# A two-layer recurrence: the input's part of each step copied into PSUM by VectorE instead of multiplied in by TensorE

**Trace summary.** One profiled execution on the slowest core, in us unless ns is written; L12 is line 12 of the kernel. 1 busy time (PEld: TensorE's weight loads), 2 busy tenths in 40 slices (PEclk: granted clock), 3 DMA queues, 4 the chain that ended last, 5 costly groups with the idle time before them and its releaser, 6 DMA issues.

```text
span 562.2 us, 98496 instructions
## 1 busy us (share of the span) xinstructions
PE 531.3 (95%) x45536; PEld 494.5 (88%) x45536; DVE 353.9 (63%) x2669; ACT 341.7 (61%) x1811; POOL 58.6 (10%) x263
## 2 busy tenths in 40 slices
PE   7679999999999999999999999999999999999997
PEld 3568989999899999999999999989999999989997
DVE  5246666666666666666666666666666666666665
ACT  2236666666666666666666666666666666666665
POOL 2001110111111111111011111011101111011100
PEclk9669999999999999999999999999999999999999
DMA  8100000000000000000000000000000000000000
GB/s 300 50 11 10 12 16 12 11 14 15 8 15 15 10 13 14 13 10 15 13 10 15 15 8 14 15 12 11 15 12 10 15 15 9 14 15 10 12 15 10
DMA packets 29177, 11.60 MB, mean 21 GB/s; under 512 B 28208, under 2 KB 28480, under 8 KB 28736
## 3 DMA queue, kind: packets, MB, share of 16 engines
q1 hardware_dynamic: 28824, 11.06, 7.3%
q10 hardware_dynamic: 296, 0.01, 0.0%
HBM read 6.86 MB, written 2.10 MB: 16 GB/s over the span
## 4 chain that ended last, share of the span: by engine, by line
PE 80%; DVE 9%; issue 6%; ACT 3%; DMA 1%; DVEq 0%; SPq 0%; ACTq 0%
PE gate_acc L417 55%; PE rnn_acc L382 13%; PE x_acc L382 11%; DVE terms L305 5%; DVE bank L310 3%; ACT gates L239 2%; DVE lstm_h L319 1%; DMA lstm_b_parts<-b_split 1%; DMA lstm_b<-lstm_b_dram 0%; DVE rnn_turned L284 0%; DVEq L304 0%; SPq L154 0%; DVE lstm_b L345 0%; ACT rnn_h L234 0%; DVE x_sums L299 0%
## 5 line engine op out<-in xcount | busy, mean ns | idle before, releaser
L417 PE MATMUL gate_acc<-lstm_h,lstm_wh 128*32 128x8 f32 x32768 | 338.9, 179 | 21.8 <-DVE lstm_h L319 15.7
L417 PEld LDWEIGHTS gate_acc<-lstm_h,lstm_wh 128*32 128x32 f32 x32768 | 318.4, 109 | 29.1 <-DVE lstm_h L319 22.2
L305 DVE SCALAR_TENSOR_TENSOR terms<-gates 128x16 f32<-128x16 f32 x512 | 88.7, 173 | 172.4 <-ACT gates L239 171.6
L234 ACT ACTIVATE rnn_h<-rnn_turned,rnn_b 128x8 f32<-128x8 f32 x528 | 112.6, 264 | 66.6 <-DVE rnn_turned L284 65.9
L239 ACT ACTIVATE gates<-gate_acc 128x24 f32<-128x24 f32 x512 | 97.9, 191 | 84.5 <-PE gate_acc L417 70.8
L417 PEld LDWEIGHTS gate_acc<-x_sums,identity 128*32 128x32 f32 x6168 | 96.7, 112 | 21.8 <-issue 0.9
L382 PE MATMUL rnn_acc<-rnn_wh,rnn_h 128*8 128x64 f32 (+3 forms) x4224 | 112.8, 223 | 2.9 <-issue 1.5
L204 POOL TENSOR_TENSOR x<-x_down,rnn_h 128x16 f32<-128x16 f32 x256 | 57.0, 223 | 484.6 <-ACT rnn_h L234 466.8
L249 ACT ACTIVATE bank<-bank 128x8 f32<-128x8 f32 x512 | 82.9, 162 | 37.1 <-DVE bank L310 3.4
L310 DVE SCALAR_TENSOR_TENSOR bank<-terms 128x8 f32<-128x8 f32 x512 | 89.5, 175 | 18.1 <-DVE terms L305 0.6
L417 PE MATMUL gate_acc<-x_sums,identity 128*32 128x24 f32 (+1 forms) x6168 | 99.3, 189 | 0.8 <-DVE x_sums L299 0.8
(11 more groups left out here) (29 smaller groups left out, 48.1 us busy)
## 6 DMA issues: line engine op xcount, KB each, us to landing
x_mm<-x_dram SPq DMA_DIRECT2D x65, 32.0 KB, 1.7
x_mm<-x SPq DMA_DIRECT2D x64, 32.0 KB, 1.7
y_dram<-y_down SPq DMA_DIRECT2D x64, 32.0 KB
x_down<-x_dram SPq DMA_DIRECT2D x1, 1888.0 KB, 8.2
lstm_wx<-lstm_wx_dram SPq DMA_DIRECT2D x1, 1024.0 KB, 5.4
lstm_wh<-lstm_wh_dram SPq DMA_DIRECT2D x1, 1024.0 KB, 7.8
rnn_wx<-rnn_wx_dram SPq DMA_DIRECT2D x1, 256.0 KB, 2.9
rnn_wh<-rnn_wh_dram SPq DMA_DIRECT2D x1, 256.0 KB, 3.1
```

What stands on the lines that cost most here:

```text
L234: nc.scalar.activation(rnn_h[:, (s + 1) % PHASES, k, cols(p + 1)], z[:, k, cols(p)], TANH, bias=rnn_b[:, k:k + 1]).then_inc(rnn_h_ready[k], 1)
L305: nc.vector.scalar_tensor_tensor(out=terms[k][:], in0=gates[k][:, 0:2], scalar=1.0, in1=gates[k][:, 2:4], op0=ALU.add, op1=ALU.mult).then_ ...
L417: last = nc.tensor.matmul(gate_acc[b][LANES * j:LANES * j + LANES, columns], stationary(j), moving, start=start, stop=True, skip_group_che ...
```

**Timings so far.**

- time, median of 3 runs: 566.12 us (565.29 to 567.1)
- the profiled execution: 563.9 us, span 562.2 us
- mean granted TensorE clock: 0.981
- busy: PE, PEld, DVE, ACT, POOL: 531.3, 494.5, 353.9, 341.7, 58.6 us
- the chain that ended last: PE 80%, DVE 9%, issue 6%, ACT 3%
- PE `gate_acc<-lstm_h,lstm_wh`: x32768, 338.9 us busy, mean 179 ns
- PE `gate_acc<-x_sums,identity`: x6168, 99.3 us busy, mean 189 ns
- DVE `terms<-gates`: x512, 88.7 us busy, mean 173 ns
- DVE `x_sums<-x_acc`: x65, 28.8 us busy, mean 443 ns
- ACT `tanh_o<-gate_acc`: x256, 47.3 us busy, mean 185 ns

**Computes.**

```python
def _L0_cond_ref(x, h0, Wx, Wh, b):        # x [8, 256, 256], h0 [8, 256]
    xW = einsum('ntd,dh->nth', x, Wx) + b
    h_t = tanh(h_{t-1} @ Wh + xW_t)
def _L1_cond_ref(x, h0, Wx, Wh, b):        # Wx, Wh [256, 1024]
    xz = einsum('ntd,dk->ntk', x, Wx) + b
    ai, af, ao, ag = split(xz_t + h_{t-1} @ Wh, 4)
    c_t = sigmoid(af) * c_{t-1} + sigmoid(ai) * tanh(ag)
    h_t = sigmoid(ao) * tanh(c_t)
x = x + _L0_cond_ref(x, cond_1024, ...)
x = x + _L1_cond_ref(x, cond_1024, ...)
```

**Change tried.** VectorE copies the step's columns of `x_sums` into the PSUM banks (`put_ifg` for both i, f, g banks, in the order between the second `make_terms` and the second `make_c`; `put_o` behind `make_h`), and TensorE's products add to them; the products with the identity are gone. Once, at the start, `set_bits` writes zeros through TensorE. The o sums lie in a bank for each half, with a tanh each. TensorE does five blocks of half 0 before it waits for half 1 of `lstm_h` (six before), then half 1 of the first bank, then the sixth block. The bias of the first recurrence is added by TensorE once a group, so that its tanh is one instruction; `lstm_bias` moves from phase 1 to phase 0; `rnn_turned` moves to SBUF; `lstm_h` has two buffers; some waits change their order. The diff, cut to its core:

```diff
-IFG0, IFG1, OUT = range(3)
-BLOCKS = (IFG, IFG, HALVES)
-FIRST = (0, IFG, 2 * IFG)
+IFG0, IFG1, OUT0, OUT1 = range(4)
+BLOCKS = (IFG, IFG, 1, 1)
+FIRST = (0, IFG, 2 * IFG, 2 * IFG + 1)
...
+EARLY = 2
+BIASES = GATES * F + F
...
-        lstm_h = sbuf("lstm_h", [128, HALVES, BATCH])
+        lstm_h = sbuf("lstm_h", [128, RING, HALVES, BATCH])
...
-        gate_acc = [psum(f"gate_acc{b}") for b in range(len(BLOCKS))]
+        gate_acc = ctx.enter_context(nc.psum_tensor("gate_acc", [128, len(BLOCKS), 512], fp32))
...
-        rnn_z = psum("rnn_turned")[:, 0:F]
+        rnn_z = sbuf("rnn_turned", [128, F])[:]
...
             def rnn_tanh(s):
                 p = s % PHASES
+
+                act.wait_ge(rnn_z_turned, s + 1)
                 if s >= PHASES:
 
                     act.wait_ge(x1_ready, min(s - PHASES + 1, T))
-                act.wait_ge(rnn_z_turned, s + 1)
-                z = rnn_z.rearrange("q (k c) -> q k c", c=LANES)
-                for k in range(HALVES):
-                    nc.scalar.activation(rnn_h[:, (s + 1) % PHASES, k, cols(p + 1)], z[:, k, cols(p)], TANH,
-                                         bias=rnn_b[:, k:k + 1]).then_inc(rnn_h_ready[k], 1)
+                z = rnn_z.rearrange("q (k c) -> q k c", c=LANES)[:, :, cols(p)]
+                if s >= LEAD:
+                    nc.scalar.activation(rnn_h[:, (s + 1) % PHASES, :, cols(p + 1)], z, TANH).then_inc(rnn_h_ready, 1)
+                else:
+                    for k in range(HALVES):
+                        last = nc.scalar.activation(rnn_h[:, (s + 1) % PHASES, k, cols(p + 1)], z[:, k], TANH,
+                                                    bias=rnn_b[:, k:k + 1])
+                    last.then_inc(rnn_h_ready, 1)
 
...
-            def out_tanh(t):
-                act.wait_ge(o_sums_ready, t + 1)
-                nc.scalar.activation(tanh_o[:], gate_acc[OUT][:, 0:HALVES * BATCH], TANH, scale=SUM_SCALE) \
-                    .then_inc(tanh_o_ready, 1)
+            def out_tanh(k, t):
+                act.wait_ge(o_sums_ready[k], t + 1)
+                nc.scalar.activation(tanh_o[:, k], gate_acc[:, OUT0 + k, 0:BATCH], TANH, scale=SUM_SCALE)
 
...
                 gate_tanh(0, t)
                 gate_tanh(1, t)
-                out_tanh(t)
+                out_tanh(0, t)
                 c_tanh(0, t)
+                out_tanh(1, t)
                 c_tanh(1, t)
                 rnn_tanh(t + LEAD)
 
...
+            def put_ifg(t):
+
+                dve.wait_ge(x_sums_ready, t // PHASES + 1)
+                part = x_sums[:, 0:2 * IFG * LANES].rearrange("q (k n c) -> q k n c", k=HALVES, c=LANES)
+                return nc.vector.tensor_copy(gate_acc[:, IFG0:IFG0 + HALVES, 0:IFG * BATCH]
+                                             .rearrange("q k (n c) -> q k n c", c=BATCH), part[:, :, :, cols(t)])
+
+            def put_o(t):
+
+                dve.wait_ge(x_sums_ready, t // PHASES + 1)
+                part = x_sums[:, 2 * IFG * LANES:].rearrange("q (k c) -> q k c", c=LANES)
+                nc.vector.tensor_copy(gate_acc[:, OUT0:OUT0 + HALVES, 0:BATCH], part[:, :, cols(t)]) \
+                    .then_inc(o_put, 1)
+
             def make_terms(k, t):
+                dve.wait_ge(gates_ready[k], t + 1)
                 if t > 0:
                     dve.wait_ge(c_kept[k], t)
-                dve.wait_ge(gates_ready[k], t + 1)
...
                     turn_x_sums(0)
+                    dve.wait_ge(bits_set, 1)
+                    put_ifg(0).then_inc(ifg_put, 1)
+                    put_o(0)
             for t in range(T):
-                if t % PHASES == PHASES - 1:
+                if t % PHASES == PHASES - 1 and t + 1 < T:
                     turn_x_sums(t // PHASES + 1)
                 make_terms(0, t)
                 make_c(0, t)
                 make_terms(1, t)
+                if t + 1 < T:
+                    put_ifg(t + 1)
                 make_c(1, t)
                 make_h(0, t)
-                rnn_turn(t + LEAD)
+                if t % PHASES > 0:
+                    rnn_turn(t + LEAD)
                 make_h(1, t)
+                if t % PHASES == 0:
+                    rnn_turn(t + LEAD)
+                if t + 1 < T:
+                    put_o(t + 1)
                 for k in range(HALVES):
                     update(k, gates[k][:, IFG]).then_inc(c_kept[k], 1)
                 make_y(t)
...
             def rnn_step(s_reg, s, group_x=None):
                 p = s % PHASES
                 if group_x is not None:
                     if s > 0:
                         pe.wait_ge(rnn_z_turned, s_reg)
-                    rnn_input(group_x)
+                    if s >= LEAD:
+                        rnn_bias()
+                    rnn_input(group_x, start=s < LEAD)
+                pe.wait_ge(rnn_h_ready, s_reg + 1)
                 for k in range(HALVES):
-                    pe.wait_ge(rnn_h_ready[k], s_reg + 1)
                     last = turned(rnn_acc, rnn_h[:, p, k, 0:BATCH * (p + 1)],
                                   lambda j: rnn_wh[:, k, F * j:F * j + F])
                 last.then_inc(rnn_z_ready, 1)
 
...
-            def upright(b, columns, stationary, moving, start=False):
-
+            def lstm_product(p, k, b, i):
+
+                n = FIRST[b] + i
                 for j in range(TILES):
-                    last = nc.tensor.matmul(gate_acc[b][LANES * j:LANES * j + LANES, columns], stationary(j), moving,
-                                            start=start, stop=True, skip_group_check=True,
+                    last = nc.tensor.matmul(gate_acc[LANES * j:LANES * j + LANES, b, BATCH * i:BATCH * i + BATCH],
+                                            lstm_wh[:, k, j, LANES * n:LANES * n + LANES], lstm_h[:, p % RING, k],
+                                            start=False, stop=True, skip_group_check=True,
                                             tile_position=(0, LANES * j))
                 return last
 
-            def add_x_sums(b, p):
-                part = x_sums[:].rearrange("q (n c) -> q n c", c=LANES)[:, FIRST[b]:FIRST[b] + BLOCKS[b], cols(p)]
-                return upright(b, slice(0, BLOCKS[b] * BATCH), lambda j: identity[:, LANES * j:LANES * j + LANES],
-                               part, start=True)
-
-            def lstm_product(k, b):
-                for i in range(BLOCKS[b]):
-                    first = LANES * (FIRST[b] + i)
-                    last = upright(b, slice(BATCH * i, BATCH * i + BATCH),
-                                   lambda j: lstm_wh[:, k, j, first:first + LANES], lstm_h[:, k])
+            def lstm_products(p, k, b, first, end):
+                for i in range(first, end):
+                    last = lstm_product(p, k, b, i)
                 return last
 
-            def lstm_step(t):
+            def set_bits():
+                for b in range(len(BLOCKS)):
+                    for j in range(TILES):
+                        last = nc.tensor.matmul(gate_acc[LANES * j:LANES * j + LANES, b, 0:BLOCKS[b] * BATCH],
+                                                idle[:, 0:LANES], idle[:, 0:BLOCKS[b] * BATCH],
+                                                start=True, stop=True, skip_group_check=True,
+                                                tile_position=(0, LANES * j))
+                last.then_inc(bits_set, 1)
+
+            def lstm_step(t, p):
                 pe.wait_ge(lstm_h_ready[0], t + 1)
-                lstm_product(0, IFG0)
-                lstm_product(0, IFG1)
+                lstm_products(p, 0, IFG0, 0, IFG)
+                lstm_products(p, 0, IFG1, 0, EARLY)
 
                 pe.wait_ge(lstm_h_ready[1], t + 1)
-                lstm_product(1, IFG0).then_inc(gate_sums_ready[0], 1)
-                lstm_product(1, IFG1).then_inc(gate_sums_ready[1], 1)
-                lstm_product(0, OUT)
-                lstm_product(1, OUT).then_inc(o_sums_ready, 1)
-
-            def next_sums(t, p):
-                for k in range(HALVES):
-                    pe.wait_ge(gates_ready[k], t + 1)
-                    add_x_sums(k, p + 1)
-                pe.wait_ge(tanh_o_ready, t + 1)
-                add_x_sums(OUT, p + 1).then_inc(x_sums_added, 1)
+                lstm_products(p, 1, IFG0, 0, IFG).then_inc(gate_sums_ready[0], 1)
+                lstm_products(p, 0, IFG1, EARLY, IFG)
+                lstm_products(p, 1, IFG1, 0, IFG).then_inc(gate_sums_ready[1], 1)
+
+                pe.wait_ge(o_put, t + 1)
+                for half in range(HALVES):
+                    lstm_product(p, 0, OUT0 + half, 0)
+                    lstm_product(p, 1, OUT0 + half, 0).then_inc(o_sums_ready[half], 1)
 
             def group(g):
                 for p in range(PHASES):
                     t = g * PHASES + p
-                    lstm_step(t)
+                    lstm_step(t, p)
                     if p == 0:
                         pe.wait_ge(x_mm_loaded, g * 16 + 16)
```

(102 more changed lines are left out.)

**Forecast.** TensorE's work and the loop through half 0 were taken to bound a step of about 2.07 us. With the loop cut from 2.08 to 2.00, 0.07 us of 256 steps saves about 18 us, giving 548 us (536 to 561).

**Effect.** The kernel now needs 10.2% less time.

The kernel after the change takes 508.47 us (median, 507.38 to 508.6), beside 565.76 us for the one before: a ratio of 0.898, with a 95% interval of 0.8959 to 0.9.

A forecast was written before the change was run, and what follows sets the result against it.

The forecast's parts named there:

- the loop through half 0 of the state: In phase 3, lstm_h of half 0, TensorE's products, gate tanh, then lstm_h again: 1.18 + 0.90 = 2.08 us a step.
- Two limits of almost the same length: TensorE's products and the loop through half 0 were both said to bound a step of about 2.07 us.
- TensorE stops being the limit: Without the identity's products, TensorE needs about 2.0 us in phase 0, less in the other phases; the loop stays the limit.
- Of the loop, only the order of the blocks is shortened: The first gate tanh waits for 64 instead of 72 instructions, about 0.08 us less, leaving 2.00 us a step.
- the 0.34 us from lstm_h of half 0 to TensorE's start: In phase 3, lstm_h starts at 302.52 and TensorE's products at 302.86, within the loop's 1.18 us.
- 0.08 us for eight instructions fewer ahead of the first gate tanh: TensorE's 128 instructions a step take 1.28 us; waiting for 64 instead of 72 was to save about 0.08 us.
- TensorE's phase 0 at about 2.0 us: TensorE's remaining work: 1.28 us of lstm_wh, 0.61 of the first recurrence, 0.1 to 0.2 for two biases.
- The first copy fits into VectorE's gap: On VectorE, the first copy fits mostly into 0.21 us between the second terms and the cell of half 1.
- the second is off the path: On VectorE, the second copy lies after lstm_h and was to add nothing to the loop.
- The slower ending: First copy delays half 1's cell and lstm_h by some 0.17 us: 2.17 us a step, about 590 us; chance 0.09.

**Why the forecast of 18 us fell short of the measured 57.**

The main cause: the change takes TensorE out of the way and at the same time shortens the loop through half 0 of the state by 0.213 us a step, where 0.08 had been forecast. A new order of two waits on VectorE (0.071 us a step) and an earlier start of TensorE behind lstm_h (0.058) were not in the sum. The shorter loop pays only with TensorE out of the way: with the identity's products kept and only the new order of waits and of blocks, the kernel took 562.79 us, 2.2 us less than before; with the copies and the rest of the change, without those two orders, 539.82 us, 25 us less; with all, 508.47 us, 57 us less.

- **Two limits of almost the same length, TensorE's work and the loop: right.** With the identity's products kept and the two orders new, the loop's other stretches became 0.087 us shorter together, but TensorE was reached late: the way from the start of lstm_h to TensorE's start grew from 0.280 to 0.366 us, and the step went from 2.071 to only 2.070 us. With the copies this way was 0.218 to 0.222 us. The forecast that TensorE stops being the limit held at the start of three phases of four: there its weight loads wait for lstm_h in every step. At the start of phase 1 it is still at the work of phase 0 and starts 0.237 us behind lstm_h, against 0.217.
- **"Of the loop, only the order of the blocks is shortened": the step that failed.** The loop was taken as 2.08 us less 0.08, to 2.00 us; it measured 1.858. One of its stretches was left out of the sum, and another was read wrongly.
  - *Left out: the order of two waits on VectorE.* The diff swaps the waits ahead of the terms, and the trace before had 0.29 us from the start of the gate tanh to that of the terms, with an instruction that only waits for the gates between them. After the swap it is 0.224 us. With the old order put back alone the kernel took 523.1 us: 14.6 us of the 57.
  - *Read wrongly: the 0.34 us from lstm_h of half 0 to TensorE's start.* It was taken for a fixed way, from one step, the start of a phase 0, in which TensorE was idle for 0.23 us:

    ```profile
    302.86 1.28 PE L417 MATMUL gate_acc<-lstm_h,lstm_wh 128*32 128x8 f32 x128 [0.23 <-DVE lstm_h L319]
    ```

    Step by step the kernel before has 0.217 us in phase 1, 0.236 in phase 3, and 0.33 and 0.34 in phases 0 and 2; the mean of 0.280 falls to 0.222. In phases 2 and 3 TensorE still had work. In phase 0 it had the loop's branch behind the identity's products of o, which waited for the tanh of o: the branch instruction, of 0.208 us, began only 0.035 us ahead of lstm_h (median), and 0.316 us ahead in the kernel after. That the branch makes the surplus of phase 0 fits these times, but no run moved it alone.
- **Not in the forecast: o by halves.** It shortened nothing: from the cell to its tanh it is 0.209 us in both kernels. But with one tanh for both halves in the faster kernel this became 0.259 us and the time 519.6 us, 11.1 us more. A piece off the path of the old loop stood in the way of the new one.
- **0.08 us for eight instructions fewer ahead of the first gate tanh: somewhat high.** With all six blocks put first again, the stretch from TensorE's start to the gate tanh grew by 0.057 us and the time by 12.5 us, to 520.98 us. That the whole stretch shrank by 0.082 us, as forecast, is in part luck: 0.026 of it is there with the six blocks first and the old order of the waits too, and so comes with the copies and the rest.
- **TensorE's phase 0 at about 2.0 us: somewhat high.** From TensorE's start in phase 0 to its start in phase 1 it is 1.909 us in the mean. The pieces of a chain, added up as the forecast did, come to more than that (1.35, 0.65 and 0.10 us in the step shown of the kernel after), because the next products start (305.53 us) before the last ones of phase 0 have ended (305.72), and the chain counts the way of each through the array.
- **The first copy fits into VectorE's gap, and the second is off the path: right.** From the second terms to the cell of half 1 the median went from 0.205 to 0.210 us, and lstm_h of half 0 follows that cell by 0.11 us in both. The page's chain runs through the first copy for 2% of the span, but lstm_h of half 0 waits for something else: it starts 0.032 us (median) behind the end of its cell's tanh in the kernels before and after and in the five variants that were run, while its distance from the start of the cell of half 1 goes from 0.109 to 0.171 us. From the cell's tanh to lstm_h it is 0.200 us, 0.199 before. The slower ending, the copy delaying lstm_h by its whole length, did not come.

The two edits put back one at a time cost 14.6 and 12.5 us, together 31.4; by the steps of the traces 0.064 and 0.052 us, together 0.128. The 3 or 4 us between fit the phase behind the loop's branch, which takes 1.889 us from lstm_h to lstm_h in the kernel after and 1.847 in its other phases, a difference that none of the four kernels with the copies and a longer loop has. It arises at the start of TensorE's products: the ninth instruction starts 0.135 us behind the first there, 0.084 in phase 3, and 0.084 to 0.089 in phase 0 of those four. What makes it was not tried, nor were the copies, the bias of the first recurrence on TensorE and the second buffer of lstm_h each alone, so that how the 25 us divide among them stays open.

**What to carry to other kernels.**

Where two limits are nearly equal, price each edit against the loop that is left once the other limit is gone: edits worth 31 us with TensorE relieved were worth 2 us without. Write out every stretch of such a loop from several steps, and look at what the diff does to each, the order of waits included: of two waits ahead of an instruction, the one that ends last should be the one that the instruction itself carries, which in these kernels is the one written first. Idle time of an engine ahead of a wait does not show that it was free to start at once: look at the same wait in other steps. And look again at what was just off the old path; the tanh of o was, and would have taken back 11 us.

**What the runs showed of the hardware that was not expected.**

A wait that stands alone in VectorE's queue delays the instruction behind it by 0.07 us once it is fulfilled, as against an instruction that waits by itself: from the gate tanh to the terms it is 0.293 to 0.300 us over the four phases before, 0.223 to 0.226 after, and 0.292 to 0.300 with the order put back.

VectorE wrote into PSUM banks that TensorE's later products add to, in each of 256 steps, and from the cell's tanh to lstm_h the path became 0.001 us longer (0.199 to 0.200). The Trainium skill (PSUM — Partial Sum Buffer, the matmul accumulator) says that a status bit which only TensorE's products change decides whether a product adds to what lies there or overwrites it. The kernel agrees with it as far as its trace shows: TensorE writes zeros into the banks once, and then only products that add.

TensorE's compare-and-branch at the end of a group took 0.208 us in the kernel before and 0.215 us after (median of 64). Where TensorE had finished early, as in the kernel after, the next step's products started 0.217 us behind lstm_h. In the kernel before, where its last products waited for another engine, they started 0.33 us behind it, which the branch would explain, but which was not tried apart.
